# Split attentions of a fused four-layer block: a new order of TensorE's work, block-diagonal key weights, and softplus halves multiplied apart

## The chip, the cores and the metric

The kernel runs on one core of a Trainium2 chip. The metric is the device time of one execution in microseconds (us); several executions give a median. A core has five engines with a queue each, which work through their instructions in order and wait for each other by semaphores: TensorE (PE, matrix products into PSUM; PEld is its weight load), VectorE (DVE), ScalarE (ACT, functions), GpSimd (POOL) and SyncE (SP, transfers). TensorE runs at one of two clocks, 1.2 or 2.4 GHz; the profile shows the granted clock as a share of 2.4 GHz.

## What is computed

The input is `x` with shape (2, 128, 16, 16): two images of 256 pixels (tokens) with 128 channels. Four layers follow each other, each with a residual. The change lies in what joins the first, the second and the third:

```python
x = x + L0_conv(gn(x), ...)      # deformable convolution: sampled images, weighted by offsets and masks
x = L1_conv(x, ...)              # linear attention with softplus features
t = to_tokens(x)
t = t + L2_attn(ln(t), ...)      # additive attention: softmax-like over tanh(q_i + k_j) . Wa
t = t + L2_ffn(ln(t), ...)       # product-key experts: two lists of 16 largest, then 16 largest sums
t = t + L3_attn(ln(t), ...)
t = t + L3_ffn(ln(t), ...)       # mixture of experts

# L1_conv
Q = softplus(Wq x + bq); K = softplus(Wk x + bk); V = Wv x + bv
KV = einsum('bmn,bcn->bmc', K, V); norm = 1 / einsum('bnm,bm->bn', Q, K.sum(-1) + EPS)
x + gamma * einsum('bnm,bmc,bn->bcn', Q, KV, norm)
# L2_attn
h = tanh(q[:, :, None, :] + k[:, None, :, :] + bt); e = exp(h . Wa + ba); a = e / (e.sum(-1) + EPS); a @ x
# L2_ffn
sim = einsum('pbnhd,hkpd->pbnhk', x @ W_q, keys)   # 8 heads, 2 halves, 64 keys of 64 numbers
```

## The kernel before, in words

Everything stays on the chip, and the order is written out by hand for each engine; nothing is planned by a program. The two images are `n` = 0 and 1, with two tiles of 128 tokens each (`HALVES[n]`). PSUM has eight banks, which stages share.

**Sampling.** For ten batches `b` (two images, five shifts each) TensorE transposes shifted images (`images_again(b)`), DVE multiplies them by window weights (`weighted_images(b)`, line 647) and adds a part (line 654), POOL adds two more (`window_adds`, line 356), and TensorE sums up (`accumulate(b)`) into bank 6 or 7. The window weights of tile `t` come from a DVE product (`tap_product(t)`, line 631), summed by TensorE in nine steps of two products (`window_sums(t)`) and copied by ACT (`window_copy(t)`). Tile 3, of image 1, comes last: its tap product stands behind the five batches of image 0. When an image is summed, ACT copies it to `dcnT` (`sampled(n)`, line 1038). Behind it a branch that data may take (`far_all_shifts`, `far_images`) skips or does offsets that reach far; with these inputs the trace shows it skipped.

**Linear attention.** TensorE multiplies `dcnT` (`residual_product(n)`), DVE adds (`residual(n)`, line 676), TensorE makes key, value and query products (`projections(n)`) and transposes tokens (`tokens(n)`). Softplus is relu(v) + ln(1 + exp(-|v|)): ACT makes both halves (`key_logs`, `query_logs`, lines 1046 to 1058), DVE adds them (`key_softplus` line 682, `query_softplus` line 686), TensorE multiplies (`key_sums`), DVE copies the result (`key_values`, lines 692 and 693), TensorE multiplies again (`numerators`), and DVE divides and norms (`linear_attended`, `norm_apply` line 471). The power of -0.5 of each norm is POOL's (`ln_pow`, line 350).

**Additive attention.** TensorE transposes the normed tokens, ACT copies them, TensorE makes `qrep` and `kcol` (`queries_and_keys(n)`), and ACT makes tanh(q + k) in eight blocks of eight (`tanhs(b)`, four per image): for image 0, block 0 is eight single tanhs (line 1087), and in blocks 1 to 3 DVE makes 4, 6 and 8 of the sums (line 754, buffer `hsum`), of which ACT takes one large tanh (line 1090). TensorE multiplies each block (`scores(b)`), ACT takes Exp (`scores_exp(n)`, line 1095), TensorE makes `values(n)` and DVE divides and norms (`attended(n)`, lines 711 to 714).

**Product keys.** `similarity_weights(half)` multiplies query weights by keys once: for each of 8 blocks and each half of 64 rows one 64x64 product, copied by DVE to `wsim` (line 758). `similarities(t)` multiplies tokens by `wsim`. `lists(t)` finds 16 largest by max, match_replace, max (lines 787, 790, 796), `largest_sums(t)` and `strike(t)` do it again on sums that POOL makes (`pair_sums`), and `inverse_sum(t)` (lines 826 and 829) makes one over the sum of exponentials, for which ACT must have done `exp_chosen(t)` (line 1131). POOL's `probabilities(t)` uses it.

Below, every product in f32 counts as two records in the profile ("passes"), and every product and transposition has line 1205, 1215, 1302 or 1348, which are helpers' lines.

## Time and profile before

| | |
|---|---|
| median of 3 runs | 229.36 us (228.62 to 229.81) |
| the profiled execution | 224.85 us |
| its span, first to last instruction | 223.1 us |
| mean granted TensorE clock in it | 0.808 of 2.4 GHz |
| busy: PE, DVE, ACT, POOL | 165.2, 146.0, 80.7, 58.7 us |
| share of the chain that ended last: PE, DVE, ACT, POOL | 42, 34, 11, 5% |

The span is one execution on the chip. Register, branch and semaphore instructions are not counted as busy; the ends of matmuls are modelled, so a busy PE is not a PE at its peak. The chain that ended last is followed back from the last instruction, at each step to what released it. A wait in square brackets is the idle time of the engine just before the row, with what ended it.

### The profile page before, as it was taken

To read this page: it belongs to the slowest core of one execution; us is meant where nothing else is said; L and a number is where in the kernel's file an instruction comes from. 1 tells how busy PE (TensorE), PEld (TensorE's weight loads), DVE (VectorE), ACT (ScalarE), POOL (GpSimd) and SP (SyncE) were. 2 spreads that over 40 slices of the span, in tenths; PEclk is the share of its full clock that TensorE was granted. 3 is DMA by queue.
4 is the path that set the end of the run, shared out by engine and by line. 5 is a ranking of instruction groups with operands and counts; after the bars stand their busy time and mean duration, and the time that the engine had idled before them with its cause. 6 is when DMAs were issued, how large, how long until landed. Compare 5 with 4: busy or idle time off the path is not lost.

```text
span 223.1 us, 2851 instructions
## 1 busy us (share of the span) xinstructions
PE 165.2 (74%) x856; PEld 101.9 (46%) x856; DVE 146.0 (65%) x728; ACT 80.7 (36%) x170; POOL 58.7 (26%) x100
## 2 busy tenths in 40 slices
PE   6899698978857799568236606930169899999994
PEld 2478398966755645333111403530054467433331
DVE  2743989854891541358999193899987557666352
ACT  4544853004405644622399501630200250622210
POOL 8730102652448000011225241252551102000000
PEclk9958999999997557967855555895555799999999
DMA  6910000000000000000000000000000000000001
GB/s 196 413 74 3 0 0 1 3 0 0 0 4 3 0 0 3 0 0 1 0 1 3 0 0 0 1 0 1 0 0 0 1 3 0 0 0 3 0 1 47
DMA packets 1283, 4.27 MB, mean 19 GB/s; under 512 B 113, under 2 KB 881, under 8 KB 1010
## 3 DMA queue, kind: packets, MB, share of 16 engines
q1 hardware_dynamic: 1120, 3.90, 4.7%
q10 hardware_dynamic: 146, 0.17, 0.2%
q8 instruction: 7, 0.11, 0.2%
q14 instruction: 10, 0.08, 0.1%
HBM read 3.81 MB, written 0.26 MB: 18 GB/s over the span
## 4 chain that ended last, share of the span: by engine, by line
PE 42%; DVE 34%; ACT 11%; POOL 5%; issue 3%; DMA 2%; POOLq 0%; DVEq 0%; ACTq 0%
PE ps L1205 39%; ACT arena L1087 7%; DVE simr L790 4%; DVE wprod L647 4%; POOL gn_sh L335 2%; DVE xl L471 2%; DVE candr L809 2%; DVE arena L631 2%; DVE conv_sb L787 2%; DVE conv_sb L796 2%; DVE arena L821 2%; DMA x_sb<-x 2%; DVE bst L460 2%; PE ps L1215 2%; DVE arena L812 1%
## 5 line engine op out<-in xcount | busy, mean ns | idle before, releaser
L1205 PE MATMUL ps<-arena,w_first 128*32 128x256 f32 (+1 forms) x200 | 23.6, 469 | 7.9 <-ACT arena L1087 7.9
L356 POOL TENSOR_TENSOR wprod<-wprod 128x256 f32<-128x256 f32 x20 | 15.4, 790 | 27.9 <-DVE wprod L647 27.9
L350 POOL TENSOR_TENSOR rstd<-veps,neg_half 128x2 f32<-128x2 f32 x10 | 7.3, 728 | 57.7 <-DVE veps L465 57.7
L1205 PEld LDWEIGHTS ps<-arena,w_first 128*32 128x32 f32 (+1 forms) x200 | 14.0, 161 | 14.8 <-ACT arena L1087 10.7
L1087 ACT ACTIVATE arena<-qrep,kcol 128x256 f32<-128x256 f32 x46 | 18.9, 494 | 3.1 <-PE ps L1205 3.0
L1205 PE MATMUL ps<-xlT,w_moe 128*128 128x512 f32 x36 | 18.7, 620 | 0.0
L647 DVE TENSOR_TENSOR wprod<-ps,win_w 128x640 f32<-128x640 f32 x20 | 15.5, 814 | 3.3 <-ACT win_w L1018 2.5
L1205 PE MATMUL ps<-idle_work 128*128 128x512 bf16 (+2 forms) x52 | 15.9, 434 | 2.1 <-POOL idle_work L324 1.4
L1215 PE MATMUL ps<-w_first,xl 128*128 128x128 f32 x20 | 6.4, 385 | 13.6 <-DVE xl L471 13.6
L1205 PE MATMUL ps<-w_first,wprod 128*128 128x128 f32 x100 | 14.2, 292 | 0.9 <-POOL wprod L356 0.9
L1205 PEld LDWEIGHTS ps<-w_first,wprod 128*128 128x128 f32 x100 | 13.1, 206 | 1.2 <-POOL wprod L356 1.1
L385 POOL TENSOR_TENSOR arena<-conv_sb 128x64 f32<-128x64 f32 (+5 forms) x28 | 7.2, 294 | 19.3 <-DVE conv_sb L796 19.3
L1205 PE MATMUL ps<-wsim,xlT 128*128 128x512 f32 x16 | 11.6, 892 | 0.5 <-ACT xlT L1067 0.5
L1215 PEld LDWEIGHTS ps<-w_first,xl 128*128 128x128 f32 x20 | 3.3, 167 | 17.9 <-DVE xl L471 16.9
L1205 PE MATMUL ps<-w_first,arena 128*50 128x128 f32 x48 | 7.5, 322 | 4.8 <-POOL arena L417 4.8
L1205 PE MATMUL ps<-w_peer,hw 50*128 50x128 f32 x8 | 2.8, 480 | 11.0 <-DVE hw L836 11.0
L1191 ACT ACTIVATE arena<-ps 128x512 f32<-128x512 f32 x9 | 5.3, 595 | 13.2 <-PE ps L1205 10.7
L1205 PEld LDWEIGHTS ps<-idle_work 128*128 128x128 bf16 x52 | 5.5, 113 | 9.5 <-issue 4.7
L396 POOL TENSOR_TENSOR arena<-arena 128x400 f32<-128x400 f32 (+1 forms) x11 | 7.7, 698 | 6.8 <-DVE arena L812 3.4
L1205 PEld LDWEIGHTS ps<-w_first,arena 128*50 128x50 f32 x48 | 6.6, 151 | 6.0 <-issue 4.6
L790 DVE MATCH_REPLACE8 simr<-conv_sb,sim 128x64 f32<-128x64 f32 x48 | 9.4, 209 | 0.0
L960 DVE TENSOR_TENSOR arena<-arena,ps 128x512 f32<-128x512 f32 x8 | 5.5, 686 | 5.8 <-PE ps L1205 5.8
(243 smaller groups left out, 353.9 us busy)
## 6 DMA issues: line engine op xcount, KB each, us to landing
w_moe<-pack_moe SPq DMA_DIRECT2D x1, 1728.0 KB, 10.6
w_peer<-pack_peer SPq DMA_DIRECT2D x1, 1057.5 KB, 6.9
w_conv<-pack_conv SPq DMA_DIRECT2D x1, 280.0 KB, 3.8
x_sb<-x SPq DMA_DIRECT2D x1, 256.0 KB, 3.5
out<-out_sb SPq DMA_DIRECT2D x1, 256.0 KB, 2.2
w_mid<-pack_mid SPq DMA_DIRECT2D x1, 232.0 KB, 3.9
w_first<-pack_first ACTq DMA_DIRECT2D x1, 167.0 KB, 3.3
rows<-row ACTq DMA_DIRECT2D x1, 2.8 KB
```

What stands on the lines that cost most here:

```text
L335: last = nc.gpsimd.tensor_scalar(gn_sh[:, dx, 1:1 + HH, w0:w1], x_sb[:, 1, :].rearrange("q (h w) -> q h w", w=WW)[:, :, w0 + dx - 1:w1 + d ...
L350: nc.gpsimd.tensor_tensor(rstd[:, tiles], veps[:, tiles], neg_half[:, tiles], ALU.pow).then_inc(s["ln_rstd"], 1)
L356: nc.gpsimd.tensor_tensor(w[:, 0:2], w[:, 0:2], w[:, 2:4], ALU.add).then_inc(s["wsum_ready"], 1)
L385: last = nc.gpsimd.tensor_tensor(cand[:, t % 2, :, at:at + m * w].rearrange("q h (i j) -> q h i j", j=w), top[:, t % 2, 0, :, i:i + m].uns ...
L396: return nc.gpsimd.tensor_tensor(out[:, t % 2], src[:, t % 2], cand[:, t % 2, :, 0:1].to_broadcast(list(src[:, t % 2].shape)), ALU.subtract)
L647: nc.vector.tensor_tensor(wprod[:, i % RING].rearrange("q k (g c) -> q (k g) c", c=CG), bank(IMG_BANKS[b % 2], 2)[:, a * C:(a + WIN) * C]. ...
L790: last = nc.vector.match_replace(simr[:, r, :], topv[:, r, 0:8], src[r], NEG)
L960: nc.vector.tensor_tensor(act_g[:, j % 2, :], act_s[:, i % 2, :], up if j == 0 else gates, ALU.mult)\
L1087: last = nc.scalar.activation(htan[:, b % 2, j, :], qrep[:, batchcols(n)], ACT.Tanh, bias=kcol[:, g:g + 1])
L1191: nc.scalar.activation(act_s[:, i % 2, :], bank((1, 6)[i % 2]), ACT.Silu).then_inc(s["silu_ready"], 1)
L1205: return nc.tensor.matmul(out, lhsT, rhs, start=start, stop=stop)
L1215: nc.tensor.transpose(out[:, a * P:(a + 1) * P], xl[:, t, 0:C], ident).then_inc(s["ln_T"], 1)
```

## The change

- DVE: `tap_product(3)` goes ahead of `weighted_images(0)`. Softplus adds and `key_values` leave DVE; the sums of block 1 go ahead of the end of image 1, whose `dcnT` copy DVE now makes; the sums of block 2 come next, then `residual(1)`, then block 3. In the first list the late norm of image 1 comes after the first max instead of after the match_replaces. `inverse_sum(0)` goes behind `norm_apply` of the second attention.
- TensorE: `key_sums` and `numerators` multiply the two softplus halves one after the other into the same sums. `window_sums(3)` is split around `residual_product(0)`. `queries_and_keys(0)` goes ahead of `accumulate(8)`, and `similarity_weights(0)` and `scores(0)` ahead of `residual_product(1)`. `similarity_weights` uses block-diagonal keys of 128 rows by 128 columns: 4 products per half instead of 8.
- ACT: makes `key_values`; no longer makes image 1's `dcnT` copy.
- POOL: builds `keys_diag` (a zero fill and two copies) early on; `probabilities(0)` goes behind `chosen_less_largest(1)` and a power.
- `hsum` lies at the end of `arena` instead of its start.

```diff
-        hsum = arena[:, 0:2 * HB * TOK].rearrange("q (a j w) -> q a j w", a=2, j=HB)
+        hsum = arena[:, TILES * NMASK * 9 - 2 * HB * TOK:].rearrange("q (a j w) -> q a j w", a=2, j=HB)
...
+            nc.gpsimd.memset(den_eps[:], 1e-6)
             nc.gpsimd.memset(rp[:, :, E:E + 2], -1.0).then_inc(s["zeros_ready"], 1)
+            link(nc.gpsimd.memset(keys_diag[:], 0.0))
+            pool.wait_ge(s["peer_in"], 16)
+            for half in range(2):
+                rows_ = slice(half * PDIM, (half + 1) * PDIM)
+                nc.gpsimd.tensor_copy(keys_diag[rows_, :, half, :], wt("peer", "pk")[rows_].rearrange("q (b k) -> q b k", k=PKEYS))\
+                    .then_inc(s["keys_ready"], 1)
+                pool.wait_ge(s["keys_ready"], half + 1)
...
             chosen_less_largest(0)
-            probabilities(0)
             chosen_less_largest(1)
             ln_pow(HALVES[1])
+            probabilities(0)
             probabilities(1)
...
+            tap_product(3)
             weighted_images(0)
             weighted_images(1)
...
             weighted_images(4)
-            tap_product(3)
...
             weighted_images(5)
-            key_softplus(0)
-            query_softplus(0)
             weighted_images(6)
-            key_values(0)
             weighted_images(7)
...
             weighted_images(9)
+
+            dve.wait_ge(s["qrep_ready"], 1)
+            dve.wait_ge(s["kcol_ready"], 1)
+            query_key_sums(1)
+            dve.wait_ge(s["wsum_used"], NBAT * TPB)
+            nc.vector.tensor_copy(dcnT[:, batchcols(1)].rearrange("q (h a w) -> q a h w", a=2, w=WW),
+                                  bank(7)[:, 0:TOK].rearrange("q (a h w) -> q a h w", a=2, w=WW)).then_inc(s["dcn_ready"], 1)
             with dve.If(far_v > 0):
                 far_all_shifts(1, 0)
+            query_key_sums(2)
             residual(1)
-
...
+            dve.wait_ge(s["htan_ready"], 2)
+            query_key_sums(3)
...
                 link(last)
+                if after_first:
+                    after_first()
                 for r in range(2 * PH_HEADS):
                     last = nc.vector.match_replace(simr[:, r, :], topv[:, r, 0:8], src[r], NEG)
                 last.then_inc(s["sim_used"], 1)
-                if between:
-                    between()
...
             strike(0)
-            inverse_sum(0)
             largest_sums(1)
             ticket = attended(1)
             strike(1)
             norm_apply(ticket, t_a[:], HALVES[1])
+            inverse_sum(0)
             inverse_sum(1)
...
             key_logs(0)
             query_logs(0)
+            act.wait_ge(s["zeros_ready"], 3)
+            key_values(0)
             tokens_copied(0)
...
-            tanhs(0)
-            sampled(1)
-            for b in range(1, NBUF):
+            for b in range(NBUF):
                 tanhs(b)
...
             def key_sums(n):
-                pe.wait_ge(s["k_sp_ready"], n + 1)
+
+                pe.wait_ge(s["k_log"], n + 1)
                 for a, t in enumerate(HALVES[n]):
-                    last = mm(bank(KV_BANK[n])[0:D1, 0:C + 1], k_sp[:, t, :], v1[:, t, :], a == 0, a == TPB - 1)
+                    for part_ in (kr, ka):
+                        last = mm(bank(KV_BANK[n])[0:D1, 0:C + 1], part_[:, t, :], v1[:, t, :],
+                                  a == 0 and part_ is kr, a == TPB - 1 and part_ is ka)
...
-                    last = mm(num_psum(n)[:, a], q_sp[:, tokcols(t)], kv_sb[:, n, :])
+                    mm(num_psum(n)[:, a], qr[:, tokcols(t)], kv_sb[:, n, :], True, False)
+                    last = mm(num_psum(n)[:, a], qa[:, tokcols(t)], kv_sb[:, n, :], False, True)
...
-                rows_ = slice(half * PDIM, (half + 1) * PDIM)
-                for b in range(PH_HEADS):
-                    last = mm(bank((3, 7)[half])[:, b * PKEYS:(b + 1) * PKEYS], pq[rows_, b, :], pk[rows_, b, :])
+                for b in range(half * PH_HEADS // 2, (half + 1) * PH_HEADS // 2):
+                    last = mm(bank((3, 7)[half])[:, b % 4 * P:(b % 4 + 1) * P], pq[:, b, :],
+                              keys_diag[:, b].rearrange("q two k -> q (two k)"))
...
+            window_sums(3, range(0, 2))
             residual_product(0)
-            window_sums(3)
+            window_sums(3, range(2, K2))
             projections(0)
...
+            queries_and_keys(0)
             accumulate(8)
-            queries_and_keys(0)
             accumulate(9)
+            pe.wait_ge(s["peer_in"], 16)
+            pe.wait_ge(s["keys_ready"], 2)
+            similarity_weights(0)
+            scores(0)
             with pe.If(far_v > 0):
                 far_images(1, 0)
             residual_product(1)
-            pe.wait_ge(s["peer_in"], 16)
-            similarity_weights(0)
-            scores(0)
+            scores(1)
+            similarity_weights(1)
             projections(1)
             tokens(1)
-            scores(1)
-            pe.wait_ge(s["dcn_ready"], NB)
-            similarity_weights(1)
             scores(2)
```

## Rows read from the trace of the kernel before

**Rows 1.** Windows: length; busy us (count) of PE, PEld, DVE, ACT, POOL; clock; DMA, GB/s.

```profile
60.00:66.00 6.00, 3.76 (x33) 3.38 (x32) 5.83 (x17) 0.00 (x0) 3.51 (x5) 1.00 0.02 4
66.00:70.00 4.00, 4.00 (x31) 3.25 (x32) 1.53 (x3) 0.95 (x3) 2.44 (x6) 0.58 0.00 0
70.00:73.70 3.70, 1.06 (x10) 0.87 (x8) 0.00 (x0) 3.61 (x11) 2.33 (x3) 0.88 0.01 4
73.70:84.00 10.30, 10.26 (x43) 6.35 (x44) 5.81 (x20) 4.92 (x8) 0.00 (x0) 0.50 0.00 0
```

**Rows 2.** Chain that ended last: start us, us, what.

```profile
58.63 0.20 DVE kv_sb L692
...
73.74 10.17 PE ps L1205 x42
...
91.45 0.70 ACT eT L1095
...
104.47 3.27 DVE simr L790 x17
...
195.21 24.61 PE ps L1205 x68
```

**Rows 3.** Timeline, 95 to 132: start us, us, instructions, idle before and releaser.

```profile
98.31 1.22 PE L1205 MATMUL ps<-kv_sb,q_sp 16*128 16x129 f32 x4 [0.77 <-DVE kv_sb L693]
...
101.58 1.15 DVE L787 MAX8 conv_sb<-ps 128x8 f32<-128x64 f32 x8
...
126.60 2.09 PE L1205 MATMUL ps<-xl,eT 128*128 128x129 f32 x8 [0.81 <-ACT eT L1095]
...
127.20 0.29 DVE L826 TENSOR_REDUCE csum<-arena 128x8 f32<-128x128 f32 x1 [4.45 <-ACT arena L1131]
...
131.10 0.14 DVE L711 TENSOR_SCALAR rden<-ps 128x2 f32<-128x2 f32 x1
```

**Rows 4.** Timeline, PE, 60 to 92.

```profile
62.08 1.28 PE L1205 MATMUL ps<-w_first,wprod 128*128 128x128 f32 x10
...
68.33 1.42 PE L1205 MATMUL ps<-xlT,w_mid 128*128 128x256 f32 x18
...
73.74 1.22 PE L1205 MATMUL ps<-dcnT,w_mid 128*128 128x256 f32 x2 [2.68 <-ACT dcnT L1038]
...
78.49 1.93 PE L1205 MATMUL ps<-arena,w_first 128*32 128x256 f32 x16
...
86.32 2.04 PE L1205 MATMUL ps<-w_peer 64*128 64x64 f32 x16
...
88.29 1.07 PE L1205 MATMUL ps<-arena,w_first 128*32 128x256 f32 x16
```

**Rows 5.** Timeline of POOL, 0 to 24.

```profile
16.55 0.72 POOL L350 TENSOR_TENSOR rstd<-veps,neg_half 128x2 f32<-128x2 f32 x1 [3.61 <-DVE veps L465]
```

**Rows 6.** Timeline, 33 to 60.

```profile
34.20 1.51 DVE L631 TENSOR_TENSOR arena<-arena,ytaps 128x1296 f32<-128x1296 f32 x1
...
43.54 1.42 POOL L356 TENSOR_TENSOR wprod<-wprod 128x256 f32<-128x256 f32 x2 [0.36 <-DVE wprod L647]
...
45.31 2.68 POOL L356 TENSOR_TENSOR wprod<-wprod 128x256 f32<-128x256 f32 x2 [0.35 <-DVE wprod L647]
...
49.32 0.67 PE L1205 MATMUL ps<-dcnT,w_mid 128*128 128x256 f32 x2 [0.56 <-ACT dcnT L1038]
...
55.48 0.62 PE L1205 MATMUL ps<-v,k_sp 128*16 128x129 f32 x4 [0.76 <-DVE k_sp L682]
```

**Rows 7.** Timeline of DVE, 64 to 112.

```profile
64.42 1.45 DVE L471 TENSOR_SCALAR xl<-t_b,mv,rstd 128x128 f32<-128x128 f32 x2
...
75.40 4.81 DVE L754 TENSOR_SCALAR arena<-qrep,kcol 128x256 f32<-128x256 f32 x18
```

**Rows 8.** Timeline of ACT, 64 to 112.

```profile
70.12 3.30 ACT L1087 ACTIVATE arena<-qrep,kcol 128x256 f32<-128x256 f32 x8
...
86.59 1.91 ACT L1090 ACTIVATE arena<-arena 128x2048 f32<-128x2048 f32 x1 [3.74 <-PE ps L1205]
```

More of the change, by code:

```diff
@@ L717, in attended, with query_key_sums @@
                 return norm_stats(t_a[:], 1e-5, HALVES[n])
+            def query_key_sums(b):
+                for j in range(ACT_ADDS[b], HB):
+                    g = b * HB // GT * GT + ORDER[b * HB % GT + j]
+                    last = nc.vector.tensor_scalar(hsum[:, b % 2, j, :], qrep[:, 0:TOK], kcol[:, g:g + 1], None, ALU.add)
+                last.then_inc(s["hsum_ready"], 1)
+            tap_product(3)
             weighted_images(0)
@@ L768, in _, with lists @@
             nc.vector.tensor_copy(xlT[:, 0:TOK], bank(KV_BANK[0])[:, 0:TOK]).then_inc(s["xlT0_ready"], 1)
-            key_values(1)
             linear_ticket = linear_attended(1)
-            def lists(t, between=None):
+            def lists(t, after_first=None):
                 topv = top[:, t % 2].rearrange("q p h k -> q (p h) k")
@@ L1034, in _ @@
             window_copy(2)
-            def sampled(n):
-                act.wait_ge(s["wsum_used"], (n + 1) * WIN * TPB)
-                nc.scalar.activation(dcnT[:, batchcols(n)].rearrange("q (h a w) -> q a h w", a=2, w=WW),
-                                     bank(6 + n)[:, 0:TOK].rearrange("q (a h w) -> q a h w", a=2, w=WW), ACT.Copy)\
-                    .then_inc(s["dcn_ready"], 1)
             def key_logs(n):
@@ L1045, in key_logs @@
                 k = kv_psum(n)[:, :, 0:D1]
-                link(nc.scalar.activation(ka[:, some], k, ACT.Abs))
+                nc.scalar.activation(ka[:, some], k, ACT.Abs)
                 nc.scalar.activation(kr[:, some], k, ACT.Relu)
+                link(nc.scalar.activation(v1[:, some, 0:C], kv_psum(n)[:, :, D1:D1 + C], ACT.Copy))
                 link(nc.scalar.activation(ka[:, some], ka[:, some], ACT.Exp, scale=-1.0))
-                nc.scalar.activation(v1[:, some, 0:C], kv_psum(n)[:, :, D1:D1 + C], ACT.Copy)
                 nc.scalar.activation(ka[:, some], ka[:, some], ACT.Ln, bias=1.0).then_inc(s["k_log"], 1)
@@ L1096, in scores_exp @@
                                      bias=wt("first", "ba")).then_inc(s["eT_ready"], 1)
-            sampled(0)
+            act.wait_ge(s["wsum_used"], WIN * TPB)
+            nc.scalar.activation(dcnT[:, batchcols(0)].rearrange("q (h a w) -> q a h w", a=2, w=WW),
+                                 bank(6)[:, 0:TOK].rearrange("q (a h w) -> q a h w", a=2, w=WW), ACT.Copy)\
+                .then_inc(s["dcn_ready"], 1)
             window_copy(3)
@@ L1105, in _ @@
             queries_and_keys(0)
-            tanhs(0)
-            sampled(1)
-            for b in range(1, NBUF):
+            for b in range(NBUF):
                 tanhs(b)
@@ L1113, in _ @@
             query_logs(1)
+            key_values(1)
             tokens_copied(1)
@@ L1288, in _, with window_sums @@
             stay_busy(2, 7)
-            def window_sums(t):
+            def window_sums(t, ps_=range(K2)):
                 pe.wait_ge(s["tprod_ready"], t + 1)
-                mm(bank(WINW_BANKS[t])[:, 0:NWIN * G], idle_work[:, 0:P], idle_work[:, 0:NWIN * G], True, False)
-                for p in range(K2):
+                if ps_[0] == 0:
+                    mm(bank(WINW_BANKS[t])[:, 0:NWIN * G], idle_work[:, 0:P], idle_work[:, 0:NWIN * G], True, False)
+                for p in ps_:
                     last = mm(tap_places(bank(WINW_BANKS[t])[:, 0:NWIN * G], 0, G, p), ident, tap_products(t, 0, G, p),
                               False, p == K2 - 1)
-                last.then_inc(s["winw_psum"], 1)
+                if p == K2 - 1:
+                    last.then_inc(s["winw_psum"], 1)
             def images(b):
```

46 lines of the change are left out of this document (14 added, 32 removed).

## The prediction, made before the changed kernel was run

> **What bounds the kernel now.** I read the chain that ended last first, since it alone says whose work sets the end. Between 44 and 110 us it hops from engine to engine, so no engine is the bound there; waits are. Then come the stage windows: from 60 to 66 us TensorE is busy 3.76 of 6 us, from 70 to 73.7 us 1.06 of 3.7, and the granted clock is 0.58 and then 0.50 between 66 and 84 us, with the one stretch of 0.88 when almost nothing was multiplied [rows 1]. Half of 2.4 GHz is 1.2 GHz, so the stage from 73.7 to 84 us is one in which TensorE is never idle and works at half speed. The chain says the same: 10.17 us of TensorE from 73.74 on, then more TensorE up to the Exp of the scores at 91.45 [rows 2]. Last, I read the timelines of single engines for prices and for who stands behind whom. Two things are to be seen there. DVE stops for 4.45 us before 127.20 in `inverse_sum(0)`, with other work queued behind it [rows 3]. And `residual_product(1)` at 73.74 comes after 2.68 us of waiting for ACT's copy of `dcnT`, which stands behind all eight tanhs of `tanhs(0)` [rows 4].
>
> All times below are in the profiled execution (224.85 us, span 223.1, so 1.75 us lie outside). The median of the runs, 229.36, is 4.5 us above it; I take the saved microseconds as the same and subtract them from the median.
>
> **1. Start of POOL.** New: a zero fill of 128x1024, and two copies of 64x512. A norm's power on POOL at 16.55 waits 3.61 us before it [rows 5]. Even at 1 us each the three fit (3 us), so I cost them at nothing; if they did not, the excess would be paid once, at most 0.5 us.
>
> **2. Last tap product and sums, 36 to 54 us.** Today `tap_product(3)` on DVE runs beside the two adds of POOL that end the first image: 2.68 us for two adds, which take 1.42 in the image before [rows 6]. Moved ahead of `weighted_images(0)`, it delays the five image products by at most its own 1.51 us [rows 6] and at least by nothing, since DVE waits there for images anyway; I take 0.9; the adds then take 1.42, so they end 0.4 us earlier (2.68 - 1.42 - 0.9). Two of nine sums now fill the gap of the `dcnT` copy, which takes some 0.4 us more out of the path. I take 0.7 us; the bounds are -0.5 (all of the delay, no relief of POOL) and 1.3.
>
> **3. Softplus halves, 54 to 64 us.** Removed from DVE: two adds, with a wait for ACT in front of each, and the copy of `kv_sb`, which stood behind an image product. Added on TensorE: key sums and numerators each have twice the products; the key sums' four passes took 0.62 us [rows 6], so 0.6 us each, 1.2 for image 0. The copy goes to ACT behind the query logs, at about 56.2 instead of 58.63 us [rows 2]. DVE loses its wait, but image 7 on TensorE stands behind the key sums and image 8 behind the numerators, so of the 2.4 us most is given back: I walk through DVE to a first `norm_apply` at 62.9, against 64.42 [rows 7]. With part 2 that is 1.5 us. Bounds: 0.3 (each doubled product on the path) and 2.4.
>
> **4. `queries_and_keys(0)` before `accumulate(8)`.** Today it runs at 68.33, behind ten half-clock products of `accumulate(8)`; ten such products take 1.28 us at full clock [rows 4]. The tokens are normed and copied 0.45 us after the second transpose, so after the change it starts at 65.3 (62.9 + 1.5 for the two norms + 0.4 transpose + 0.5 copy). The first tanh comes 1.6 us later, at 66.9 against 70.12 [rows 8]: 3.2 us gained.
>
> **5. From the first tanh to the Exp of the scores.** Today 70.12 to 91.45, 21.3 us. Three causes go: `dcnT` leaves ACT's queue, and with it the 2.68 us wait of residual 1 [rows 4]; DVE makes the sums of block 1 before it, so ACT does not wait; and the key weights' 32 products become 16. Here is the sum for TensorE. Today's work from 73.74 to 91.44 is 17.7 us, 12.6 of it before the second sixteen key products at 86.32, the first to run at full speed again. Sixteen score passes take 1.07 us at full and 1.93 at half clock [rows 4], a factor 0.55, so all of it at full clock is 5.1 + 12.6 x 0.55 = 12.1 us. The sixteen 64x64 products take 2.04 us at full clock, 0.127 us each, and the 128x128 ones 0.128 each [rows 4]: half the rows gives no discount, so halving their number saves 1.0 us twice, and 10.1 us are left. The first block of them (1.0) runs before `tanhs(0)` ends at 66.9 + 3.3 = 70.2 [rows 8]. So from 70.2: 9.1 us of products and about 1 us of waiting for `tanhs(1)`, which is done at 73.0 (four single tanhs of 0.41 and one of 1024 values, by half of the 1.91 us for 2048 about 1.0 [rows 8]): 80.3. The branch around the far images now stands between scores 0 and residual 1, with nothing to hide it; the trace shows it only beside waits: the first such branch lies in the 0.56 us before residual 0 [rows 6], which ends with ACT's copy. So it costs between 0 and 0.6, unless jumping costs more when nothing else is queued; I take 0.6: 80.9. DVE is not late: its 18 sums take 4.81 us [rows 7] and are spread over 67 to 75 us. ACT's last two blocks, at most 0.8 + 1.9 and 1.9 us, end by 77.6. So the Exp starts at 81.0, 10.4 us earlier than 91.45.
>
> The Trainium skill says otherwise on the key weights: "TensorEngine Tiling (Array Packing)", section Theoretical Speedup, states that contractions of 64 rows or fewer can be packed for up to twice the speed, which block-diagonal weights would give up. The rows above show no such discount in this kernel.
>
> **6. Exp to the first list.** Numerators 1 stand right in front of the similarities, at half clock 1.22 us for four passes [rows 3]; they double, +1.2, and the wait for DVE's `kv_sb` in front of them (0.77) goes: a loss of 0.4, or a gain of 0.1 at full clock. I take a loss of 0.4: the first list starts at 91.6 instead of 101.58.
>
> **7. Lists and norms, 101 to 136 us.** `norm_apply` moves ahead of sixteen match_replaces, 3.27 us in the chain [rows 2]. Behind it stand transpose, copy, queries and all tanhs of image 1; ACT has to finish a list copy first, so I take 2.8 (2.3 to 3.3). Values 1 end at 128.69 today [rows 3], so 2.8 less. On DVE the wait of 4.45 and the 0.5 us of `inverse_sum(0)` leave the way to `attended(1)`, which starts at 131.10 today; both inverse sums move into the time in which DVE waits for similarities. DVE alone would allow 4.9 us, values 2.4 + 2.8 = 5.2: 4.8 taken. POOL's `probabilities(0)` is moved behind a power, and ACT's `exp_unchosen(0)`, `exp_chosen(1)` and the token copy wait for it; I find them done 0.5 us before the transposed tokens come. If they are late, that time is lost one for one.
>
> After that DVE's lists run back to back to 168 us and the rest is unchanged, so gains there carry through. Sum: 10.4 - 0.4 + 4.8 = 14.8, less 0.4, since part 3's doubled products are priced at full clock and some may run at half: 14.4. **224.85 - 14.4 = 210.4 for the profiled execution, 229.4 - 14.4 = 215.0 for the median.** The words "without idle products" have no edit behind them in the diff: nothing is added or saved for them.
>
> **Rivals.**
> - *The clock stays at 1.2 GHz from 70 to 84 us* as now [rows 1]. For it: TensorE still has short idle pieces at 63 to 65 us (1.6 us against 2.2 today) and near 72. Against: both are shorter than the idle pieces after which the clock fell here, and the 64-row products, in whose stretch it stayed low, go. Then part 5's 9.1 us cost 9.1 / 0.55 = 16.5: Exp at 87.3, gain 4.1 in place of 10.4, median 221.3. Chance 0.15.
> - *Half of part 7 fails*: the norm is early but ACT's or POOL's moved chain holds `attended(1)`. Gain 2.3 in place of 4.8: 217.5. Chance 0.09.
> - *The key weights save nothing*: 64-row products that ran two at a time would cost what half as many 128-row ones cost, and the 2.0 us of part 5 go: 217.0. The 0.127 against 0.128 us speaks against it [rows 4]. This is where the page named above would lead. Chance 0.04.
> - *No change of the end*: gains of parts 4 and 5 are swallowed because DVE's list stage gets later by the doubled products and waits that I have not seen; 229. Chance 0.05.
> - *Slower*: the tail. From 195.21 on the chain is TensorE alone for 24.61 us [rows 2], now at full clock. If the clock rises later than now in the new order, each microsecond of it costs 0.8 more; from 18 us at half clock on the gain is gone, and all 24.6 give +19.7: 234.7. Against: the products in front of the tail are untouched. Chance 0.07.
>
> **How the numbers follow.** Forecast 0.60 at 215.0. 8 in 10 has to take in the clock rival at 221.3 and, below, full clock for image 1's scores too (three to four times 0.87 us): 211. So 211 to 222. A measurement of this kernel can tell about 0.5% from no change. Faster by more: 0.60 + 0.15 + 0.09 + 0.04 = 0.88; within: 0.05; slower: 0.07.
>
> **What would show it.** In the changed profile: first tanh near 66.9; Exp of scores near 81 and a granted clock of about 1.0 from 70 to 81 (about 0.5 is the clock rival); first list near 91.6; no DVE wait of 4 us in front of a csum; `attended(1)` near 116.5; the chain from there on as now. An Exp of scores later than 88, or `attended(1)` later than 122, makes the forecast wrong.

## The result, and the profile after

| | before | after | forecast |
|---|---|---|---|
| median | 225.89 us (10 runs, 221.35 to 229.81) | 206.81 us (10 runs, 205.96 to 207.35) | 215.0 (211 to 222) |
| ratio, with its 95% interval | | 0.926 [0.922, 0.930] | 0.937 |
| the profiled execution | 224.85 us | 206.77 us | 210.4 |
| its span | 223.1 us | 205.0 us | |
| mean granted TensorE clock in it | 0.808 | 0.842 | |
| first tanh | 70.12 | 66.44 | 66.9 |
| Exp of the scores, image 0 | 91.45 | 80.12 | 81.0 |
| first list | 101.58 | 89.19 | 91.6 |
| `attended(1)` | 131.10 | 113.58 | 116.5 |

The changed kernel is 8.2 us faster than forecast, and faster than the lower end of the range. Executions of the kernel before scatter with the clock that they are granted: the ratio goes by the faster five of the ten (221.35 to 224.19 us, median 223.56), and the other five, among them the three behind the forecast's base, took 227.59 to 229.81.

The windows of the profile after, over the four stretches of [rows 1] (length; busy us and count of PE, PEld, DVE, ACT, POOL; clock; DMA, GB/s):

```profile
60.00:66.00 6.00, 3.85 (x40) 2.86 (x39) 5.73 (x14) 0.62 (x2) 2.53 (x5) 1.00 0.01 3
66.00:70.00 4.00, 4.00 (x29) 3.99 (x22) 1.69 (x4) 3.91 (x11) 3.78 (x8) 0.57 0.00 0
70.00:73.70 3.70, 3.70 (x45) 2.08 (x43) 3.10 (x11) 3.70 (x8) 0.82 (x1) 1.00 0.00 0
73.70:84.00 10.30, 8.49 (x72) 4.96 (x72) 5.04 (x20) 7.70 (x17) 0.00 (x0) 1.00 0.01 2
```

For TensorE the first two stretches look as before, with the same fall of the clock at 66 us. From 70 to 73.7 us TensorE is now busy all the time where it was busy 1.06 us, and the clock from 73.7 on is 1.00 where it was 0.50.

The timeline of TensorE after, against [rows 4] and [rows 3] (start us, us, instructions, idle before and what ended it):

```profile
63.54 0.33 PE L1212 MATMUL ps<-w_first,xl 128*128 128x128 f32 x1 [1.33 <-DVE xl L479]
...
65.03 1.06 PE L1202 MATMUL ps<-xlT,w_mid 128*128 128x256 f32 x18 [0.47 <-ACT xlT L1060]
66.01 4.13 PE L1202 MATMUL ps<-w_first,wprod 128*128 128x128 f32 x20
69.98 1.06 PE L1202 MATMUL ps<-keys_diag,w_peer 128*128 128x128 f32 x8
70.96 1.07 PE L1202 MATMUL ps<-arena,w_first 128*32 128x256 f32 x16
71.97 0.70 PE L1202 MATMUL ps<-dcnT,w_mid 128*128 128x256 f32 x2
...
73.59 1.16 PE L1202 MATMUL ps<-keys_diag,w_peer 128*128 128x128 f32 x8
...
86.13 0.38 PE L1202 MATMUL ps<-kv_sb,qa 16*128 16x129 f32 x2
...
87.07 5.16 PE L1202 MATMUL ps<-wsim,xlT 128*128 128x512 f32 x8
```

Residual 1 at 71.97 has no wait: the 2.68 us are gone, and the branch of the far images, which stands right ahead of it now, leaves no idle time. Eight passes of the block-diagonal key weights take 1.06 and 1.16 us where sixteen took 2.04 at full clock.

The timelines of DVE after, against [rows 3] and [rows 7], and of ACT, against [rows 8]:

```profile
62.72 1.45 DVE L479 TENSOR_SCALAR xl<-t_b,mv,rstd 128x128 f32<-128x128 f32 x2
...
70.18 0.42 DVE L743 COPY dcnT<-ps 128x256 f32<-128x256 f32 x1 [2.04 <-PE ps L1202]
...
89.19 1.15 DVE L778 MAX8 conv_sb<-ps 128x8 f32<-128x64 f32 x8
...
113.58 0.14 DVE L703 TENSOR_SCALAR rden<-ps 128x2 f32<-128x2 f32 x1
...
116.91 0.60 DVE L479 TENSOR_SCALAR xl<-t_a,mv,rstd 128x128 f32<-128x128 f32 x2
117.44 0.28 DVE L819 TENSOR_REDUCE csum<-arena 128x8 f32<-128x128 f32 x1
```

```profile
66.44 4.90 ACT L1080 ACTIVATE arena<-qrep,kcol 128x256 f32<-128x256 f32 x12
...
80.12 0.69 ACT L1088 ACTIVATE eT<-ps,w_first 128x512 f32<-128x512 f32 x1 [1.50 <-PE ps L1202]
```

The 4.45 us of waiting ahead of the csum [rows 3] are gone. The timeline of POOL shows that its new work at the start costs nothing:

```profile
13.01 0.95 POOL L343 MEMSET keys_diag<- 128x1024 f32 x1
14.03 1.28 POOL L347 COPY keys_diag<-w_peer 64x512 f32<-64x512 f32 x2
16.71 0.72 POOL L358 TENSOR_TENSOR rstd<-veps,neg_half 128x2 f32<-128x2 f32 x1 [1.41 <-DVE veps L473]
...
46.03 1.41 POOL L364 TENSOR_TENSOR wprod<-wprod 128x256 f32<-128x256 f32 x2 [0.38 <-DVE wprod L655]
```

The norm's power still waits 1.41 us [rows 5], and the last two adds of image 0 take 1.41 instead of 2.68 us [rows 6]. At the end of the chain that ended last, the tail stands as it was [rows 2], 18.06 us earlier:

```profile
177.15 24.61 PE ps L1202 x68
```

### The profile page after: what moved, and what is told of

Read it like the earlier page. It is cut to its first block, busy times and chain, and to the rows that moved or that the text cites. A ratio compares the mean times of both kernels' runs of the same rounds, so it can differ in the third digit from the quotient of the medians.

```text
span 205.0 us, 2859 instructions
## 1 busy us (share of the span) xinstructions
PE 159.2 (78%) x856; PEld 98.9 (48%) x856; DVE 144.2 (70%) x721; ACT 80.8 (39%) x173; POOL 59.4 (29%) x104
## 4 chain that ended last, share of the span: by engine, by line
PE 44%; DVE 40%; POOL 4%; issue 4%; ACT 3%; DMA 2%; POOLq 0%; DVEq 0%
PE ps L1202 40%; DVE simr L783 6%; DVE conv_sb L787 4%; DVE conv_sb L778 3%; DVE candr L800 3%; DVE arena L812 3%; POOL gn_sh L335 2%; DVE arena L639 2%; PE ps L1301 2%; DVE xl L479 2%; DVE wprod L655 2%; DVE arena L803 2%; DVE arena L797 2%; DMA x_sb<-x 2%; DVE bst L468 2%
## 5 line engine op out<-in xcount | busy, mean ns | idle before, releaser
L1202 PE MATMUL ps<-arena,w_first 128*32 128x256 f32 (+1 forms) x200 | 22.0, 430 | 7.9 <-ACT arena L1080 7.9
L364 POOL TENSOR_TENSOR wprod<-wprod 128x256 f32<-128x256 f32 x20 | 14.1, 726 | 27.2 <-DVE wprod L655 27.2
L1202 PE MATMUL ps<-idle_work 128*128 128x512 bf16 (+2 forms) x52 | 16.6, 450 | 2.6 <-POOL idle_work L324 1.4
L1202 PE MATMUL ps<-w_first,wprod 128*128 128x128 f32 x100 | 14.4, 299 | 0.0
L1212 PE MATMUL ps<-w_first,xl 128*128 128x128 f32 x20 | 5.9, 365 | 9.9 <-DVE xl L479 9.9
L1202 PE MATMUL ps<-w_peer,hw 50*128 50x128 f32 x8 | 2.8, 481 | 10.4 <-DVE hw L829 10.4
```

The source lines that it names most:

```text
L364: nc.gpsimd.tensor_tensor(w[:, 0:2], w[:, 0:2], w[:, 2:4], ALU.add).then_inc(s["wsum_ready"], 1)
L1202: return nc.tensor.matmul(out, lhsT, rhs, start=start, stop=stop)
L1212: nc.tensor.transpose(out[:, a * P:(a + 1) * P], xl[:, t, 0:C], ident).then_inc(s["ln_T"], 1)
```

## The experiments

Times are medians; milestones are from each run's profile. Against 206.81 us for the changed kernel (Exp at 80.12, `attended(1)` at 113.58) unless said otherwise.

### Is it the clock that the kernel before lost? (e9)

The kernel before, with idle products where TensorE waited:

```diff
+            pe.wait_ge(s["x2T_ready"], 1)
+            stay_busy(8, 5)
             transposed(1, 0, bank(KV_BANK[0]))
             accumulate(8)
             queries_and_keys(0)
             accumulate(9)
+            stay_busy(18, 3)
             with pe.If(far_v > 0):
```

> The kernel before with idle products and nothing else: eight ahead of the transposes of the first normed tokens, eighteen ahead of residual product 1, so that TensorE has no idle stretch of 2 us from 56 to 73 us. Theory A: the clock is a part of part 5; work of 17.7 us falls to 12.1 us, so the Exp of the scores comes 5 to 6 us earlier, ratio about 0.975. Theory B: nearly the whole gain of the change, 15 us or more, ratio 0.935. A third case: the clock does not hold or the idle products stand in the way, ratio 1.0 or above.

Measured: 218.97 us, ratio 0.976 [0.969, 0.982] to the kernel before. TensorE's timeline there, ACT's copy of `dcnT`, and the windows:

```profile
73.34 0.59 PE L1205 MATMUL ps<-dcnT,w_mid 128*128 128x256 f32 x2
73.86 2.00 PE L1205 MATMUL ps<-w_peer 64*128 64x64 f32 x16
```

```profile
71.75 0.36 ACT L1038 ACTIVATE dcnT<-ps 128x256 f32<-128x256 f32 x1
```

```profile
70.00:85.00 15.00, 14.95 (x130) 8.74 (x128) 6.97 (x23) 10.23 (x16) 2.36 (x3) 1.00 0.01 2
```

Theory A: the Exp comes at 85.15 instead of 91.45. Residual 1 takes 0.59 us instead of 1.22 but starts only 0.4 us earlier than in [rows 4], although ACT copies `dcnT` at 71.75 instead of 73.33: the queries run at full clock and the first tanh comes at 68.54, but the added products end only at 73.50 and now hold residual 1 up for more than 1 us. So, between these profiles, at least 6.3 of the 11.3 us gained at the Exp can be had by the clock alone, with every other product where it was.

### Order around residual 1, and the key weights (e5, e7, e12, e4, e13, e14)

Each of two covers undone alone: first the queries of image 0 behind image 8 again (e5),

```diff
-            queries_and_keys(0)
             accumulate(8)
+            queries_and_keys(0)
             accumulate(9)
```

> The changed kernel with the queries and keys of image 0 behind the eighth accumulation again. Theory A: first tanh 1.2 us (ten full-clock products) to 2.3 us (half clock) later than 66.4, and the Exp as much later. Theory B: TensorE's later queue hides it, Exp within 0.4 us of 80.1.

then the copy of `dcnT` on ACT again, with residual 1 ahead of the key weights (e7; DVE's old order around it, not shown, comes back too):

```diff
             accumulate(9)
+            residual_product(1)
             similarity_weights(0)
             scores(0)
-            residual_product(1)
-            scores(1)
-            similarity_weights(1)
             projections(1)
             tokens(1)
+            scores(1)
+            similarity_weights(1)
...
-            for b in range(NBUF):
+            tanhs(0)
+            act.wait_ge(s["wsum_used"], 2 * WIN * TPB)
+            nc.scalar.activation(dcnT[:, batchcols(1)].rearrange("q (h a w) -> q a h w", a=2, w=WW),
+                                 bank(7)[:, 0:TOK].rearrange("q (a h w) -> q a h w", a=2, w=WW), ACT.Copy)\
+                .then_inc(s["dcn_ready"], 1)
+            for b in range(1, NBUF):
```

> The changed kernel with image 1's sampled sums copied by ACT behind the first eight tanhs again, and with TensorE's and DVE's old order around residual 1 (key weights stay block-diagonal). Theory A (order and clock both): TensorE waits 2 to 3 us for ACT, the clock falls, Exp 5 to 8 us later than 80.1. Theory B (the clock alone made the gain of this stage): if the clock stays at 1.0 here, Exp within 1.5 us of 80.1; if it falls, 4 to 6 us later.

Measured: 206.38 and 208.51 us; the Exp at 80.10 and 80.15: theory B in both, neither moves it. In e5 the ten products of image 8 nearly fit into the time in which ACT copies the tokens (first tanh at 66.68; the clock of that profile is 1.00 from 66 to 70 us, where the changed kernel has 0.57), and in e7 the tanhs begin so early that ACT's copy lets residual 1 wait only 0.47 us:

```profile
70.11 0.70 PE L1204 MATMUL ps<-dcnT,w_mid 128*128 128x256 f32 x2 [0.47 <-ACT dcnT L1103]
```

e7 loses its 1.7 us later: in its profile the clock falls at about 85.5 instead of 86.6, and more of the numerators and similarities run at half. In the kernel before, the ten products of image 8 stood in front of the queries at half clock:

```profile
66.20 2.34 PE L1205 MATMUL ps<-w_first,wprod 128*128 128x128 f32 x10
```

Both undone at once (e12, the two edits above together):

> The changed kernel with two of its edits undone at once: the queries of image 0 stand behind the products of image 8 again, and the copy of dcnT for image 1 stands in ScalarE's queue behind the first eight tanhs again, with residual 1 ahead of the first key weights. Undone one at a time, neither moved the Exp of the scores (80.10 and 80.15 us against 80.12). Theory A, that the two cover for each other and that what they keep away is an idle stretch of TensorE in front of residual 1: the wait there is 2 us or more (2.68 before the change), the granted clock falls to about 0.5 between 70 and 85 us, the Exp comes 3 to 6 us later, at 83 to 86, and the median is 209 to 213 us. Theory B, that the order of TensorE's work around residual 1 is worth nothing and the clock stays up for another reason (the block-diagonal weights and the earlier norm): the clock stays at 1.0 through 70 to 84, the Exp is within 1 us of 80.1, and the median is 206 to 208.

Measured: 210.97 us. TensorE's timeline of e12:

```profile
71.08 0.73 PE L1204 MATMUL ps<-dcnT,w_mid 128*128 128x256 f32 x2 [2.12 <-ACT dcnT L1103]
71.61 1.90 PE L1204 MATMUL ps<-keys_diag,w_peer 128*128 128x128 f32 x8
...
78.47 1.16 PE L1204 MATMUL ps<-keys_diag,w_peer 128*128 128x128 f32 x8
```

and its windows:

```profile
71.80:75.00 3.20, 3.20 (x25) 2.01 (x23) 3.16 (x12) 1.87 (x4) 0.00 (x0) 0.50 0.00 0
75.00:85.00 10.00, 9.19 (x88) 5.20 (x85) 4.12 (x14) 7.69 (x13) 0.00 (x0) 1.00 0.01 2
```

Theory A holds in kind: the two edits cover for each other, the wait and the fall of the clock are back, and the time is 4.2 us longer. In size it is smaller: the Exp is at 82.72, 2.6 us later and not 3 to 6, as the clock is back after 3.2 us. Of the 2.6 us 1.0 stands already at the first tanh (67.45), since here the ten products in front of the queries take 1.74 us at half clock. In the kernel before the clock stayed down for 13.4 us after the same wait. Its windows, cut at the fall and the rise:

```profile
72.80:86.20 13.40, 12.46 (x60) 7.08 (x60) 5.81 (x20) 5.82 (x11) 0.00 (x0) 0.50 0.01 1
86.20:90.00 3.80, 3.80 (x40) 2.69 (x36) 0.69 (x1) 3.19 (x2) 0.00 (x0) 0.97 0.00 0
```

What differs in that stretch is the key weights. First in the changed kernel, 64-row products again (e4; DVE's copies to `wsim` take their old layout too, not shown):

```diff
-                for b in range(half * PH_HEADS // 2, (half + 1) * PH_HEADS // 2):
-                    last = mm(bank((3, 7)[half])[:, b % 4 * P:(b % 4 + 1) * P], pq[:, b, :],
-                              keys_diag[:, b].rearrange("q two k -> q (two k)"))
+                rows_ = slice(half * PDIM, (half + 1) * PDIM)
+                for b in range(PH_HEADS):
+                    last = mm(bank((3, 7)[half])[:, b * PKEYS:(b + 1) * PKEYS], pq[rows_, b, :], pk[rows_, b, :])
```

> The changed kernel with the key weights as before: 32 products of 64 rows by 64 columns in place of 16 of 128. Theory A (a pass costs the same whatever its rows): two passes' sets of 1.0 us more on TensorE. The first set lies in front of scores 0 and has up to 1 us of cover, the second on the path: Exp of the scores 1 to 2 us later than 80.1. Theory B (64-row products run two at a time): Exp unchanged. Theory C (the 64-row products also cost the clock): granted clock 0.5 somewhere from 73 to 86 us and the Exp 3 us or more later.

Measured: 208.49 us, with the Exp at 81.28, and TensorE's timeline:

```profile
69.36 2.00 PE L1203 MATMUL ps<-w_peer 64*128 64x64 f32 x16
...
73.92 2.00 PE L1203 MATMUL ps<-w_peer 64*128 64x64 f32 x16
```

Sixteen 64-row passes take 2.00 us, 0.125 each, at full clock; eight of 128 rows take 1.06, 0.133 each. So halving the count saves 0.94 and 0.84 us, as priced, and the clock stays at 1.00 from 70 to 85 us, as in the changed kernel. From first tanh to Exp it is 15.36 us instead of 13.68, so the time is theory A's: here a pass of 64 rows costs about what one of 128 does. The Trainium skill ("TensorEngine Tiling (Array Packing)", Theoretical Speedup) gives up to twice the speed for contractions of 64 rows or fewer that are packed; these rows show no such gain for the 64-row products as this kernel issues them.

Then the same edit on top of e12 (e13):

> The kernel in which both covers of residual 1 are undone (210.97 us; the granted clock falls at 71.8 us and is back at 75.0; Exp of the scores at 82.72), with the key weights as 64-row products again. In the kernel before, the clock falls in front of residual 1 too, at 72.9, but is back only at 86.2. Theory A, that the 64-row products are what kept it down there, so that the block-diagonal weights and the order gain more together than each alone: the clock is at 0.5 from about 72 to 83 us or later, the Exp comes at 86 to 89, and the median is 214 to 218 us. Theory B, that they only cost their price (0.9 us at half clock and 0.9 at full): the clock is back by 76 to 78, the Exp comes at 84 to 85, and the median is 212.5 to 213.5.

Measured: 216.2 us, the Exp at 87.54. The timeline of TensorE and the windows of e13:

```profile
69.72 1.22 PE L1205 MATMUL ps<-dcnT,w_mid 128*128 128x256 f32 x2 [2.55 <-ACT dcnT L1104]
70.88 3.67 PE L1205 MATMUL ps<-w_peer 64*128 64x64 f32 x16
...
82.31 2.13 PE L1205 MATMUL ps<-w_peer 64*128 64x64 f32 x16
```

```profile
69.00:82.60 13.60, 12.88 (x62) 7.37 (x62) 5.81 (x20) 5.62 (x12) 0.93 (x1) 0.50 0.00 1
82.60:85.00 2.40, 2.40 (x28) 2.12 (x31) 0.52 (x1) 2.38 (x2) 0.00 (x0) 0.99 0.00 0
```

Theory A: with the 64-row products behind the wait, the clock is down for 13.6 us, nearly as long as in the kernel before. The clock falls here before the first of them starts, so they do not make it fall; they stand in the stretch in which it does not come back. The four kernels together:

| | new order | both covers undone |
|---|---|---|
| 128-row keys | 206.81 | 210.97 |
| 64-row keys | 208.49 | 216.20 |

The order is worth 4.2 us with the new keys and 7.7 with the old, the keys 1.7 and 5.2. Together they are worth 9.4 us, 3.5 more than 4.2 + 1.7. Two runs stand behind 208.49, 207.50 and 209.47, so the surplus is known to about 1 us; how long the clock was down is read from one profile of each.

And the kernel before with the new key weights as the only edit (e14; the queries' softplus is summed in place to make room):

```diff
+            link(nc.gpsimd.memset(keys_diag[:], 0.0))
+            pool.wait_ge(s["peer_in"], 16)
+            for half in range(2):
+                rows_ = slice(half * PDIM, (half + 1) * PDIM)
+                nc.gpsimd.tensor_copy(keys_diag[rows_, :, half, :], wt("peer", "pk")[rows_].rearrange("q (b k) -> q b k", k=PKEYS))\
+                    .then_inc(s["keys_ready"], 1)
...
+            pe.wait_ge(s["keys_ready"], 2)
             similarity_weights(0)
```

> The kernel before with the block-diagonal key weights alone (built by GpSimd at its start, 16 products of 128 rows in place of 32 of 64). To make room, the queries' softplus is summed in place; nothing else differs. Theory A, that the 64-row products kept the clock down for the 13 us from 73 to 86: the clock is back at 1.0 at 77 to 79 us, the Exp comes at 85.5 to 88 in place of 91.45, and the ratio to before is 0.972 to 0.985. Theory B, that only the products' own time goes (1.9 us of 3.67 at half clock, 1.0 of 2.04 at full): the clock stays at 0.5 until 83 to 85, the Exp is at 88.5 or later, and the ratio is 0.985 to 0.995.

Measured: 217.9 us, ratio 0.967 [0.959, 0.975] to the kernel before. The timeline of TensorE and the windows of e14:

```profile
73.54 0.70 PE L1212 MATMUL ps<-dcnT,w_mid 128*128 128x256 f32 x2 [2.66 <-ACT dcnT L1045]
74.07 1.05 PE L1212 MATMUL ps<-keys_diag,w_peer 128*128 128x128 f32 x8
```

```profile
73.50:85.00 11.50, 10.65 (x104) 6.27 (x105) 6.98 (x23) 9.36 (x15) 0.00 (x0) 1.00 0.01 1
```

Better than either theory: the wait of 2.66 us is still there, and yet the clock never falls in this stretch; the Exp is at 83.58. One edit, priced at 2.0 us, brings 7.4 us at the median (225.25 for the kernel before on the same chip; against its one execution of 221.38 us it would be 3.5); the four runs lie at 217.26 to 219.54. What made the clock hold through that wait isn't settled: up to the wait nothing differs but POOL's work at the start and the summing in place, which DVE does at 56.6 us.

### Softplus halves and the tap product (e6, e8)

Halves added on DVE again (e6):

```diff
             weighted_images(5)
+            key_softplus(0)
+            query_softplus(0)
             weighted_images(6)
...
-                    for part_ in (kr, ka):
-                        last = mm(bank(KV_BANK[n])[0:D1, 0:C + 1], part_[:, t, :], v1[:, t, :],
-                                  a == 0 and part_ is kr, a == TPB - 1 and part_ is ka)
+                    last = mm(bank(KV_BANK[n])[0:D1, 0:C + 1], kr[:, t, :], v1[:, t, :], a == 0, a == TPB - 1)
```

> The changed kernel with the softplus halves added on DVE (in place) and one product each, as before; the copy of the key sums stays on ACT. Theory A (the doubled products are nearly given back by the waits they replace): first norm of image 0 0.5 to 1.5 us later than 62.7; from Exp to first similarity 7.5 to 8 us in place of 6.95, because DVE's adds stand in front. Theory B (doubled products are a cost): both stages 0.3 to 0.6 us shorter.

Measured: 208.6 us; first tanh at 67.57, Exp at 81.81. TensorE waits longer for the first norm of image 0:

```profile
64.10 0.33 PE L1226 MATMUL ps<-w_first,xl 128*128 128x128 f32 x1 [2.52 <-DVE xl L479]
```

The halves are worth 1.8 us, so theory B is out: the adds with their waits cost the path more than the doubled products do (0.38 us per two passes). Theory A holds at the first norm (63.27, 0.55 us later) but priced the second stage too high: from Exp to first similarity it is 7.19 us, not 7.5 or more. Between first norm and Exp 1.1 us more are lost: the clock is 0.50 from 66 to 71.6 us, where the changed kernel is back at 1.00 from 70 on. The copy of the key sums stays on ACT here; that move, and the new place of `hsum`, were not run by themselves.

The last tap product back behind the image products, its sums unsplit (e8):

```diff
-            tap_product(3)
             weighted_images(0)
...
             weighted_images(4)
+            tap_product(3)
```

> The changed kernel with the last tap product back behind the first five image products on VectorE, and its nine window sums in one piece behind residual 0. Theory A, the price of the prediction (0.7 us): GpSimd's two adds that end the first image take about 2.7 us again in place of 1.4 to 2.2, the first norm comes 0.5 to 1.0 us later than 62.72, and the time is 207.3 to 207.8. Theory B, that the delay by the moved product is all given back by the images it delays: first norm within 0.3 us of 62.72 and a time within 0.5 us of 206.8.

Measured: 208.02 us; the first norm is at 64.02 instead of 62.72, the Exp at 81.43. POOL's timeline shows the reason named beforehand:

```profile
45.98 2.68 POOL L364 TENSOR_TENSOR wprod<-wprod 128x256 f32<-128x256 f32 x2 [0.35 <-DVE wprod L655]
```

It is worth 1.2 us, more than both theories had. POOL's relief is 2.68 - 1.41 = 1.27 us and the first norm gains 1.3, and the two adds start at 46.03 with the early product and at 45.98 without: its delay of the images, put at 0.9 us, costs next to nothing.

### The lists (e1, e2, e3)

The kernel before with only the list edits (e1), and the changed kernel without them (e2); e1 is e2's diff the other way round:

```diff
             chosen_less_largest(0)
+            probabilities(0)
             chosen_less_largest(1)
             ln_pow(HALVES[1])
-            probabilities(0)
...
-                if after_first:
-                    after_first()
                 for r in range(2 * PH_HEADS):
                     last = nc.vector.match_replace(simr[:, r, :], topv[:, r, 0:8], src[r], NEG)
                 last.then_inc(s["sim_used"], 1)
+                if after_first:
+                    after_first()
...
             strike(0)
+            inverse_sum(0)
             largest_sums(1)
...
             norm_apply(ticket, t_a[:], HALVES[1])
-            inverse_sum(0)
```

> The kernel before with part 7 alone (early norm, inverse_sum moved, POOL's probabilities behind the power). Theory A, the gain is a sum of waits taken out: from first list to attended(1) 24.4 to 24.8 us in place of 29.5, so 4.8 us faster than before, ratio about 0.979. Theory B, the gain is nearly all TensorE's clock between 70 and 87 us: the list part was hidden anyway, at most 1 us, ratio 0.995 to 1.0.

> The changed kernel with part 7 undone. Theory A: 4.8 to 5.5 us slower than the changed kernel, near 212, with a DVE wait of 3 to 5 us in front of the first csum. Theory B: within 1 us of the changed kernel.

Measured: e1 219.77 us (217.54 to 223.52), ratio 0.969 [0.960, 0.979] to the kernel before; first list to `attended(1)` 24.72 us, against 29.52. e2 took 214.03, 7.2 us longer, with `attended(1)` at 119.38. That is theory A in both, with some 2 us more than it had priced, and the wait is back on DVE:

```profile
115.49 0.29 DVE L819 TENSOR_REDUCE csum<-arena 128x8 f32<-128x128 f32 x1 [4.45 <-ACT arena L1128]
...
122.72 1.14 DVE L479 TENSOR_SCALAR xl<-t_a,mv,rstd 128x128 f32<-128x128 f32 x2
```

With only `inverse_sum(0)` and `probabilities(0)` undone, and the early norm kept (e3):

> The changed kernel with inverse_sum(0) put back in front of attended(1) on VectorE, and probabilities(0) back ahead of image 1's power on GpSimd; the early norm_apply of image 0 stays. Undoing both this and the early norm cost 7.2 us (214.03 against 206.81). Theory A, that the two parts add as priced (2.8 us for the norm, the rest for the inverse sum): a wait of about 4 us in front of the csum comes back, attended(1) is later by 2 to 3 us, at 115.5 to 117, and the time is 209 to 210. Theory B, that the inverse sum carries most of it, since VectorE is the engine that comes last to attended(1): attended(1) at 118 or later, and 211 to 214. Theory C, that with the values early the wait for the inverse sum is hidden: within 1 us of 206.8.

Measured: 209.1 us, `attended(1)` at 116.14, and half the wait:

```profile
112.25 0.29 DVE L819 TENSOR_REDUCE csum<-arena 128x8 f32<-128x128 f32 x1 [2.31 <-ACT arena L1128]
```

Theory A, save that the wait is 2.3 and not 4 us. By the medians the inverse sum brings 2.3 us and the early norm the other 4.9 of 7.2, but the two runs of e3 lie 1.6 us apart. Between first list and `attended(1)`, where both edits act, the profiles have 24.39 us in the changed kernel, 27.52 in e3 and 29.52 in e2: 3.1 for the inverse sum, 2.0 for the early norm. Both are on the path, one behind the other.

### More idle products (e10, e11)

In the changed kernel the clock is still 0.52 from 86.5 to 90 and 0.50 from 97 to 124 us. Idle products there (e10):

```diff
+            stay_busy(9, 3)
             transposed(2, 0, bank(KV_BANK[0]))
...
             for b in range(NBUF, BUFFERS):
+                stay_busy(13 if b == NBUF else 6, 4)
                 scores(b)
             values(1)
+            stay_busy(18, 4)
             transposed(2, 1, bank(KV_BANK[1]))
```

> The changed kernel with idle products in the gaps of TensorE from 83 to 117 us. If the clock at 1.2 GHz is on the path in front of the similarities (0.7 us of transposes and 3.8 us of products on the chain at 117 to 122 us), 1.5 to 2.5 us faster than the changed kernel, near 204.7. If DVE's lists hide it or the idle products delay the scores, 0 or 1 us slower.

Measured: 204.92 us (204.14 to 205.95), 0.913 [0.906, 0.920] of the kernel before and 1.9 us better than the changed kernel: the best version here. Similarities 0 take 3.70 instead of 5.16 us, and DVE's first sixteen maxima run without a break:

```profile
88.22 2.20 DVE L778 MAX8 conv_sb<-ps 128x8 f32<-128x64 f32 x16
```

Of the 2.0 us between the two profiles, 0.8 stand already at the Exp (79.34), ahead of the first added product, and are scatter of the executions; 0.2 come up to the first list, 0.3 up to `attended(1)` and 0.8 behind it. With 49 more in front of the third transposition of the peer weights (e11):

```diff
             for t in range(TILES):
+                if t == 2:
+                    stay_busy(40, 2)
                 if t >= 2:
                     pe.wait_ge(s["hw_ready"], t - 1)
+                if t == 2:
+                    stay_busy(9, 2)
```

> The kernel that has idle products between 83 and 117 us (204.92 us) with more of them, 40 and 9 in front of the third transposition of the peer weights, where TensorE waits at 150 to 158 us with a granted clock of 0.57. Theory A, that the clock there is on the path: a time 0.5 to 1.5 us under 204.92. Theory B, that VectorE's lists set the end of that stretch: within 0.5 us of 204.92, the clock at 1.0 from 150 on with nothing gained. Theory C, that idle products stand in front of work that is ready: 0.5 us or more above.

Measured: 212.89 us, 8.0 worse than e10: theory C. TensorE's timeline:

```profile
141.06 0.79 PE L1202 MATMUL ps<-w_peer,hw 50*128 50x128 f32 x2 [11.36 <-DVE hw L829]
142.19 12.73 PE L1202 MATMUL ps<-idle_work 128*128 128x512 bf16 x48 [0.34 <-issue]
154.86 1.95 PE L1202 MATMUL ps<-w_first,arena 128*50 128x128 f32 x16
```

The idle products stand behind an 11.36 us wait instead of filling it, and in front of sixteen passes that e10 starts at 143.91. Here they cost their full time; those of e9 overran their wait by about 1 us and still paid, by the clock that they kept up.

## Why the prediction was wrong

The median is 8.2 us below the forecast and 4.2 below the range. Two things make that up: a base that was 5.8 us too high (229.36 for 223.56, the executions that the ratio goes by) and gains that were 2.4 us too low (16.8 for 14.4). In the profiles, which the parts below break up, it is 4.5 us of base (224.85) and 3.7 of gains (18.1 for 14.4).

- **The base.** The step that subtracts the saved time from the median of 229.36 failed first. The profiled execution, 224.85, was nearer, and from 223.56 the same 14.4 us lead to 209.2. The gain depends on the clock that the kernel before happens to be granted (one execution of 221.38 us had a mean of 0.827, one of 227.97 had 0.795), and the range did not take in that scatter.
- **Part 6 failed in its sign.** Exp to first list was to lose 0.4 us and gained 1.1 (10.13 to 9.07 us). The numerators were priced doubled and at half clock; the clock was still 1.00 (0.38 us per two passes), so that eight passes take 1.27 us where four took 1.22, and the wait of 0.77 went. I should have carried full clock over from part 5, and the end named for it, a gain of 0.1, was a wrong sum too: eight passes at full clock cost what four cost at half, so by the same rows it is a gain of 0.8. The rest came ahead of the numerators, in the two transposes (0.59 us for 0.73) and the norm's power on POOL (0.70 for 0.90).
- **Part 5: the size nearly held, the causes did not.** The Exp came 11.3 us earlier, 10.4 forecast: the first tanh was 0.5 us earlier than forecast, and the 0.6 us put down for the branch was zero. But I let the lost wait and the key weights stand side by side, the one as the clock's cause, the other as 2.0 us of products. Runs show that they overlap: either alone keeps the clock or brings it back early (e4, e12, e14), and without both it is down for 13.6 us (e13). The keys alone are worth 1.7 us in the new order and 5.2 behind the wait.
- **Part 4: the time held, the reason only in part.** The first tanh came at 66.44, within 0.5 us of the forecast. Of the 3.7 us gained, 1.7 are the earlier norm; the other 2.0 are the queries, which in the kernel before stood behind ten products of image 8 at half clock (2.34 us). The new order takes these away, but so does the clock: with it kept up in the kernel before, the first tanh comes 1.6 us earlier with the norm where it was (68.54, e9), and in e5, behind the ten products at full clock, it comes only 0.24 us later than in the changed kernel.
- **Parts 2 and 3** were forecast at 0.7 us and, with it, 1.5 at the first norm: 62.72 for 62.9. Undone one at a time they cost 1.3 and 0.55 us there (e8, e6), and 1.2 and 1.8 at the end: the rest of e6 came with a clock that was back later, which the sum had no term for.
- **Part 7** was forecast at 4.8 us and gave 5.1 between first list and `attended(1)` (29.52 to 24.39). Undone, it cost 7.2 at the end (e2), 6.9 in the profiles: 0.7 ahead of the first list, where the clock of e2 fell sooner (0.64 from 84 to 86.5 us against 1.00), 5.1 from there to `attended(1)`, 0.5 in the norm behind it, which takes 0.60 instead of 1.14 us, and 0.6 that I can't place.
- **The deduction of 0.4 us** for doubled products at half clock had no ground: they run at full clock.
- Part 1, the key products' price, the csum's wait and the untouched tail came as forecast.

The profile's 3.7 us beyond the sum are thus 0.9 (Exp), 1.5 (part 6), 0.3 (part 7 up to `attended(1)`), 0.6 (behind it) and 0.4 (deduction).

The rivals: the clock did not stay down (1.00 from 70 to 84 us); what was said against it, that the 64-row products stand where it stayed low, is borne out by e13 against e12, though the new order alone was enough to keep it up (e4). The keys did save something (e4). The moved chains of ACT and POOL did not hold `attended(1)`. The tail took 24.61 us before and after, so the slower case did not come. My lower end of 211 stood on one doubtful gain alone, the scores of image 1 at full clock, which did not come (1.93 us each); of the five small gains that did come, part 6's lay outside its own bounds, and all five fell on one side.

## What to carry to other kernels

Where a stage runs at half clock, price an edit by the whole stretch that it may bring back to full clock, and ask which of several edits is enough for that: two that cover the same wait do not add, and one undone alone proves nothing. Take the base from as many executions as there are when their clock differs. Idle products pay where TensorE waits anyway and cost the time by which they end later than the wait.

## What the runs showed of the hardware beyond that

- After a wait of 2.1 to 2.7 us in the same place, TensorE's clock fell to 1.2 GHz for 3.2 us with 128-row key products behind it (e12), for 13.4 and 13.6 us with 64-row ones (the kernel before, e13), and not at all in e14. What it is about the 64-row products was not taken apart.
- In the execution of e1 that was profiled, whose first part is that of the kernel before, the clock is 0.50 from 74 to 107 us without a break, and the Exp is at 95.12 instead of 91.45: one place where executions of the same program part.
- Up to the first norm the changed kernel and nine of its variants (e2 to e5, e7, e10 to e13) run the same program, and that norm starts at 61.94 to 62.77 us. Ends of single profiles that differ by less than 0.8 us show nothing; stretches within them can.
- POOL's two adds take 1.41 us beside DVE's image products and 2.68 beside its tap product (e8).
